# One graph network kernel on Trainium2: additions on GpSimd held until after VectorE's distance operands, a normalisation moved to ScalarE, and another opening and end

## The chip, the core and the metric

The kernel runs on one core of a Trainium2 chip. TensorE (PE; its weight loads are listed as PEld), VectorE (DVE), ScalarE (ACT), GpSimd (POOL) and SyncE (SP) each work through an instruction list of their own; semaphores tie them together. The metric is the device time of one execution in microseconds (us).

## What is computed

32 samples of 256 nodes with 128 features each, all in fp32. Two residual blocks follow one another: a graph convolution, and a block with a convolution over the nodes, a message pass weighted by feature distance, and a GRU cell.

```python
h = relu(layernorm(x))                              # over the 128 features
d = adj.sum(axis=1) ** -0.5
x = x + (d[:, :, None] * adj * d[:, None, :]) @ (h @ weight) + bias
h = relu(layernorm(x))                              # input of the second block
c = relu(bn1(conv1d(h.T, conv1_w)))                 # 1 tap
x_conv = relu(bn2(conv1d(c, conv2_w)) + h.T).T      # 17 taps over the nodes
s = h @ w_se.T + b_se                               # 3 features of a node
dist = |s|^2[:, None] + |s|^2[None, :] - 2 s @ s.T
msg = relu(h @ w_msg.T + b_msg)
x_nmp = (exp(-dist) * adj) @ msg
gi = concat(x_conv, x_nmp) @ w_ih.T + b_ih;  gh = h @ w_hh.T + b_hh
r, z = sigmoid(gi_r + gh_r), sigmoid(gi_z + gh_z)
n = tanh(gi_n + r * gh_n)
x = x + (1 - z) * n + z * h
```

## The kernel before

**Tiling.** The samples go in 16 pairs (PAIRS). A pair's tile has 4 blocks (TILES) of 128 nodes by 128 features, or transposed 128 features by 512 columns (two samples of 256). Exact fp32 products are made of three matmuls of rounded parts (hi*hi, hi*lo, lo*hi: lines 328 to 330), so most operands exist as `_hi` (made by ScalarE) and `_lo` (made by VectorE or GpSimd).

**Order.** Nothing schedules the work: the file holds one hand-written list for each engine, an opening that brings the first three pairs under way, and then `sweep`, which runs `step(h)` for h = 2 to 17, the same code with `exists` and `q = h % 2` as its only switches. In step h the pairs at different stages overlap: pair h+2 is loaded, its adjacency transposed (L341, `transpose_adj`) and its rows measured; pair h+1 gets its first layer (`aggregate` L351, `project` L360, `residual0` L846, row statistics L814 to L829, normalisation L859, `transpose_h` L366, hT); pair h its first convolution, distance operands (L882 to L898), distances, messages (L472); pair n = h-2 its 17 taps and its gates; pair h-3 its way back (`transpose_y` L372) and out. The 17 taps cost the pair's two samples the `own_conv` (odd steps, L409, 60 matmuls) and `shared_conv` (even steps, L437, 63 matmuls), which are cut into pieces, `conv(0, 14)` and so on, and laid between TensorE's other work.

**The instructions that the change touches.**
- GpSimd in a step: `split_c1` (L1238, c1_lo of the first convolution's result c1), `add_pairs` (L1227, L1229, L1232, sums of neighbouring rows of c1), both from the moment c1 is there; `root_x1` (L1178, rstd1 of pair h+1 by a power), `bias_x` (L1173), in odd steps `split_sums` (L1246), then `root_x` (L1165 to L1169, roots, scale and shift of pair h+2).
- VectorE in a step: gate work of pair h-3, the distance operands (`distance_operands`, tile k_node, L882 to L898), `message_bias` L1008, `residual0` L846 and `measure_x1`, in odd steps `join` L1041 (the sum cr of both halves of the taps), `norm_x1` L859, `mask` L1000 (kernel times adjT), statistics of pair h+2, xc_lo L1124, hT_lo L865, nmp_lo L1004, gates.
- ScalarE in a step: the gates' tanh, c1 in two parts (`first_layer_rows`: c1_hi L673, c1 L675), copies out of PSUM, exp L695, xc_hi L666, adjT L631, hT_hi L779, hT L787, h0 (`relu_h0` L637, four ACTIVATE operations with one scale and one shift per row).
- TensorE waits in a step: `transpose_h` for xn1 (from L859), the first product with hT for hT_hi and hT_lo, `transpose_k` L452 for k_node, `transpose_y` for the new state (L987).
- The last two steps, h = 16 and 17, run the same code with only pairs 13 to 15 left in it, then a tail turns the last pair's state back (L613) and adds it.

The normalisation before is one VectorE operation a block:

```python
last = dve.tensor_scalar(xn1[:, t, :], RES[d][:, t, :], mean1[:, t:t + 1], rstd1[:, t:t + 1],
                         ALU.subtract, ALU.mult)
```

## Time and profile before

| | |
|---|---|
| median of 3 runs (lowest to highest) | 454.48 us (453.49 to 455.05) |
| the profiled execution | 453.31 us, of which the profile's span is 451.5 |
| TensorE busy | 386.4 us (86%), 2376 matmuls |
| VectorE busy | 347.7 us (77%) |
| ScalarE busy | 234.1 us (52%) |
| GpSimd busy | 165.2 us (37%) |
| mean granted TensorE clock | 0.961 |

The span begins with the first instruction and ends with the last; the 1.8 us that the execution took beside it are start and end of the program. The opening lasts until about 75 us of the span, the steps h = 2 to 15 until about 413, and the last two steps and the tail the remaining 38. In the rows a time is the start in us of the span, then the duration, the engine, the line, the operation, output <- inputs, the tile, and, in brackets, how long the engine had been idle and what released it.

### The profile page before, as it was taken

What the parts mean: (1) busy time and instruction counts of PE and PEld (TensorE: products, weight loads), DVE (VectorE), ACT (ScalarE), POOL (GpSimd) and SP (SyncE); (2) the same over time, 40 slices, a digit from 0 to 9 for tenths busy, and PEclk for the clock granted to TensorE, in tenths of its full rate; (3) what the DMA queues carried; (4) which work ended last, traced back from release to release, by engine and by line L of the source; (5) the groups of instructions that cost most, each with busy time, mean ns of one, the idle gap of its engine ahead of it and who ended that gap; (6) DMA issues with size and microseconds to landing.
All of it is one profiled execution on the core that took longest, in us unless ns stands there. A gap on an engine that the chain in (4) does not pass through costs nothing.

```text
span 451.5 us, 7082 instructions
## 1 busy us (share of the span) xinstructions
PE 386.4 (86%) x2376; PEld 340.0 (75%) x2376; DVE 347.7 (77%) x844; ACT 234.1 (52%) x513; POOL 165.2 (37%) x174
## 2 busy tenths in 40 slices
PE   6737747998899979998999979998999899987975
PEld 6536736978797968878797969787797879775953
DVE  3698396969796987979796979789796979684353
ACT  3426754575556545566556546554557554642132
POOL 3657324336243353343243533345333524140000
PEclk9986976999999999999999999999999999999888
DMA  6700202003030200303030302102030000000000
GB/s 214 246 1 1 70 0 71 3 0 94 0 96 0 72 23 1 94 1 94 1 93 0 93 0 62 31 27 66 1 94 0 25 0 25 0 25 0 25 23 23
DMA packets 26938, 19.15 MB, mean 42 GB/s; under 512 B 1440, under 2 KB 26656, under 8 KB 26784
## 3 DMA queue, kind: packets, MB, share of 16 engines
q1 hardware_dynamic: 26096, 18.55, 13.7%
q10 hardware_dynamic: 816, 0.27, 0.2%
q8 instruction: 14, 0.23, 0.2%
q14 instruction: 12, 0.10, 0.1%
HBM read 14.62 MB, written 4.19 MB: 42 GB/s over the span
## 4 chain that ended last, share of the span: by engine, by line
DVE 50%; PE 26%; issue 10%; ACT 8%; POOL 3%; DMA 1%; DVEq 0%; POOLq 0%; SPq 0%
DVE xn L859 6%; DVE stats L814 5%; PE psum L328 5%; PE psum L437 4%; PE psum L330 4%; PE psum L329 4%; DVE kern L1000 4%; DVE stretch_b L1015 3%; PE psum L409 3%; DVE RES L846 3%; POOL rstd L1178 3%; DVE stretch_a L1133 2%; DVE stretch_a L1137 2%; ACT stretch_a L798 2%; ACT stretch_a L657 2%
## 5 line engine op out<-in xcount | busy, mean ns | idle before, releaser
L1238 POOL TENSOR_TENSOR c_lo<-c,c_hi 128x512 fp32r<-128x512 f32 x16 | 26.1, 1631 | 77.9 <-ACT c L675 77.8
L1165 POOL TENSOR_TENSOR roots<-powers,minus_half 128x8 f32<-128x8 f32 x16 | 26.8, 1674 | 59.2 <-DVE powers L829 44.4
L1178 POOL TENSOR_TENSOR rstd<-power,minus_half 128x4 f32<-128x4 f32 x16 | 21.8, 1360 | 59.5 <-DVE power L829 59.5
L1004 DVE TENSOR_TENSOR nmp_lo<-psum,nmp_hi 128x512 fp32r<-128x512 f32 x16 | 11.1, 691 | 40.4 <-ACT nmp_hi L702 40.4
L328 PE MATMUL psum<-hT_hi,w_hi 128*128 128x512 f32 x64 | 29.4, 460 | 12.8 <-DVE hT_lo L865 12.8
L1246 POOL TENSOR_TENSOR sums_lo<-sums,sums_hi 128x650 fp32r<-128x650 f32 x16 | 24.9, 1558 | 38.2 <-ACT sums_hi L661 38.2
L637 ACT ACTIVATE h<-X,shift,scale 128x128 f32<-128x128 f32 x64 | 26.3, 483 | 22.0 <-POOL shift L1169 22.0
L685 ACT ACTIVATE kL<-psum 32x256 fp32r<-32x256 f32 x32 | 12.0, 376 | 48.7 <-PE psum L452 48.2
L472 PE MATMUL psum<-kern,msg 128*128 128x256 f32 x128 | 32.1, 396 | 4.8 <-DVE kern L1000 4.8
L859 DVE TENSOR_SCALAR xn<-RES,mean,rstd 128x128 f32<-128x128 f32 x48 | 30.3, 692 | 5.6 <-POOL rstd L1178 5.6
L351 PE MATMUL psum<-adjT,h 128*128 128x256 f32 x128 | 30.5, 381 | 3.6 <-ACT h L637 3.6
L472 PEld LDWEIGHTS psum<-kern,msg 128*128 128x128 f32 x128 | 25.2, 198 | 9.2 <-issue 5.1
L437 PE MATMUL psum<-sums_hi,w_hi 128*128 128x256 f32 x168 | 30.0, 297 | 0.0
L437 PE MATMUL psum<-sums_hi,w_lo 128*128 128x256 f32 x168 | 28.6, 289 | 0.0
L351 PEld LDWEIGHTS psum<-adjT,h 128*128 128x128 f32 x128 | 23.1, 190 | 6.8 <-ACT h L637 4.3
L631 ACT ACTIVATE adjT<-psum 128x256 f32<-128x256 f32 x64 | 23.6, 381 | 8.5 <-PE psum L341 8.4
L437 PE MATMUL psum<-sums_lo,w_hi 128*128 128x256 f32 x168 | 27.6, 289 | 0.0
L328 PEld LDWEIGHTS psum<-hT_hi,w_hi 128*128 128x128 f32 x64 | 12.4, 194 | 20.2 <-DVE hT_lo L865 16.2
L1000 DVE TENSOR_TENSOR kern<-kern,adjT 128x512 f32<-128x512 f32 x32 | 20.6, 682 | 8.6 <-ACT kern L695 8.6
L409 PE MATMUL psum<-c_hi,w_hi 128*128 128x256 f32 x160 | 24.6, 305 | 2.7 <-ACT c_hi L673 2.7
L330 PE MATMUL psum<-hT_lo,w_hi 128*128 128x512 f32 x64 | 26.1, 408 | 0.0
L329 PE MATMUL psum<-hT_hi,w_lo 128*128 128x512 f32 x64 | 26.0, 407 | 0.0
(150 smaller groups left out, 1130.4 us busy)
## 6 DMA issues: line engine op xcount, KB each, us to landing
ADJ<-in_adj SPq DMA_DIRECT2D x32, 256.0 KB, 3.1
X<-in_x SPq DMA_DIRECT2D x15, 256.0 KB, 3.7
out_y<-stretch_a SPq DMA_DIRECT2D x15, 256.0 KB, 2.3
stretch_a<-in_w SPq DMA_DIRECT2D x1, 1088.0 KB, 7.6
w_f<-in_wih SPq DMA_DIRECT2D x1, 384.0 KB, 4.6
X<-in_x ACTq DMA_DIRECT2D x1, 256.0 KB, 4.2
out_y<-stretch_a SPq DMA_DIRECT2D x2, 128.0 KB, 1.8
w_f<-in_whh SPq DMA_DIRECT2D x1, 192.0 KB, 3.9
```

Source lines behind the costliest of these rows:

```text
L328: pe.matmul(out, lh, rh, start=first, stop=False)
L329: pe.matmul(out, ll, rh, start=False, stop=False)
L330: return pe.matmul(out, lh, rl, start=False, stop=last)
L351: last = pe.matmul(out[:, b * N:(b + 1) * N], h0[:, b * NT + mt, :], adjT[d][:, b, mt, :], start=mt == 0, stop=mt == NT - 1)
L409: last = pe.matmul(ps_own[p][:, z * N:(z + 1) * N].rearrange("p (g j) -> p g j", g=4), w(w_lo if part == 1 else w_hi, OWN + ((z * 2 + p) * ...
L437: last = pe.matmul(out.rearrange("p (g j) -> p g j", g=4), w(w_lo if part == 1 else w_hi, at + t * P), sums_parts[part == 2][:, signal, :, ...
L472: last = pe.matmul(ps_nmp[:, b * N:(b + 1) * N], msg[:, b * NT + mt, :], edges[:, b, mt, :], start=mt == 0, stop=mt == NT - 1)
L637: last = act.activation(h0[:, t, :], X[q][:, t, :], ACT.Relu, scale=scale0[:, t:t + 1], bias=shift0[:, t:t + 1])
L859: last = dve.tensor_scalar(xn1[:, t, :], RES[d][:, t, :], mean1[:, t:t + 1], rstd1[:, t:t + 1], ALU.subtract, ALU.mult)
L1000: dve.tensor_tensor(edges[:, b], kern[:, b], adjT[d][:, b], ALU.mult).then_inc(edges_ready, 1)
L1165: pool.tensor_tensor(roots0[q][:], powers0[:], minus_half[:], ALU.pow).then_inc(roots0_ready, 1)
L1178: pool.tensor_tensor(rstd1[:], power1[:], minus_half[:, 0, :], ALU.pow).then_inc(rstd1_ready, 1)
```

## The change

The file's lines move down by 5 to 73. Six things change.

1. **Held additions.** GpSimd's `split_c1` and `add_pairs` wait for `k_node_ready` 7*(h+1), the last instruction of VectorE's `distance_operands` of the step. c1 gets two buffers, and ScalarE's `first_layer_rows` becomes `c1_parts` with a switch for each of its parts.
2. **hT ahead of xc.** ScalarE writes hT before xc_hi, VectorE hT_lo before xc_lo.
3. **The normalisation of the residual rows** in the steps is four ScalarE operations (`norm_x1`, L734, Identity with scale rstd1 and bias shift1) in place of four on VectorE. GpSimd makes shift1 (L1351, mean1 * rstd1, mean1 now with its sign turned). In the opening it stays on VectorE. On VectorE `measure_x` moves ahead of the mask, and in odd steps `join` behind the statistics.
4. **TensorE's list.** Six matmuls of the taps stand before `transpose_y`; `aggregate` takes h0 in halves; in step 16 `transpose_y` comes after 30 pieces of the taps; messages(1) go into step 2.
5. **The opening** is laid out anew: GpSimd makes the eight small vectors of weights and biases (which wait for the load of `cols` and `bse`) before the roots of pair 0 instead of after; pair 1's x plus bias goes into the buffer of msg; on TensorE `own_conv(1)` is cut in other pieces, `aggregate(2)`, `project(2)` and `transpose_h(2)` come earlier.
6. **The end.** Step 17 goes. Its gates are written out (`last_gates`), into PSUM banks that are free by then, with 15 matmuls of three gates ahead of the first wait; VectorE and ScalarE get a tail of their own that works on the last pair in halves.

The diff, cut to its core ("..." marks what is left out):

```diff
@@ TensorE, step(h)
+                    if is_first(n):
+                        messages(1)
...
-                if exists(h - 3):
-                    if exists(h):
-                        pe.wait_ge(c1_ready, h + 1)
+                conv(0, 6)
+                if exists(h - 3) and exists(h):
+                    pe.wait_ge(c1_ready, h + 1)
                     transpose_y(h - 3)
-                conv(0, 14)
+                conv(6, 14)
...
+                if exists(h - 3) and not exists(h):
+                    transpose_y(h - 3)
                 conv(30, 46)
@@ TensorE, after the steps
+                product(ps_ghn_last, weight(WHH + g), hp, True, True).then_inc(ghn_done, 1)
+                product(ps_r_last, weight(WHH + r), hp, True, False)
+                product(ps_r_last, weight(WIH + 3 * P + r), mp, False, False)
+                product(ps_z_last, weight(WHH + z), hp, True, False)
+                product(ps_z_last, weight(WIH + 3 * P + z), mp, False, False)
+                pe.wait_ge(n_in_ready, LAST)
+                product(ps_gin, weight(WIH + 3 * P + g), mp, True, False)
+                transpose_y(LAST - 1)
+                pe.wait_ge(xc_hi_ready, PAIRS)
+                pe.wait_ge(xc_lo_ready, PAIRS)
...
@@ ScalarE
+            def norm_x1(n, d):
+                act.wait_ge(shift1_ready, n - 2)
+                for t in range(TILES):
+                    last = act.activation(xn1[:, t, :], RES[d][:, t, :], ACT.Identity, scale=rstd1[:, t:t + 1],
+                                          bias=shift1[:, t:t + 1])
+                last.then_inc(xn1_ready, 1)
@@ ScalarE, step(h)
+                if exists(h + 1):
+                    norm_x1(h + 1, (d + 1) % 4)
                 if exists(h + 2):
                     copy_adj(h + 2, (d + 2) % 4)
...
-                if q == 0 and exists(n):
-                    split_xc(n)
                 if exists(h + 1):
                     act.activation(hT[:, (d + 1) % 4], ps_hT, ACT.Relu).then_inc(hT_ready, 1)
+                if exists(n):
+                    split_xc(n)
@@ VectorE, step(h)
                     residual0(h + 1, 1 - q, (d + 1) % 4)
-                    measure_x1(h + 1, (d + 1) % 4)
-                if q == 1 and exists(n):
-                    join(h - 1, n, 1)
+                    measure_rows(h + 1, (d + 1) % 4)
+                    combine_rows(h + 1)
...
-                if exists(h + 1):
-                    norm_x1(h + 1, (d + 1) % 4)
@@ GpSimd, opening
             pool.wait_ge(dve_prep, 1)
-            root_x(0, 0)
-            pool.wait_ge(weights_in[0], 32)
-            bias_x(0, 0)
             pool.wait_ge(weights_in[3], 32)
...
             pool.tensor_scalar(gate_bias[:, 2:3], cols[:, HH_N:HH_N + 1], 0.5, None, ALU.mult).then_inc(vectors_ready, 2)
+            root_x(0, 0)
+            pool.wait_ge(weights_in[0], 32)
+            bias_x(0, 0)
+            bias_x(1, 1, msg)
             root_x(1, 1)
@@ GpSimd, step(h)
                 if exists(h):
+                    pool.wait_ge(k_node_ready, 7 * (h + 1))
                     split_c1(h, q)
-                    add_pairs(h)
+                    add_pairs(h, q)
                 if exists(h + 1):
                     root_x1(h + 1)
+                    pool.wait_ge(rstd1_ready, h + 2)
+                    pool.tensor_tensor(shift1[:], mean1[:], rstd1[:], ALU.mult).then_inc(shift1_ready, 1)
```

The lists of three engines at the places that matter. VectorE in step 3, an odd one, from the normalisation of pair 4 to the lo parts, before:

```order
163 L859 TENSOR_SCALAR xn<-RES,mean,rstd 128x128 x4
164 L1000 TENSOR_TENSOR kern<-kern,adjT 128x512 x2
165 L814 BN_STATS stats<-X 128x6 x4
166 L820 TENSOR_TENSOR parts<-stats 128x4x2
167 L821 TENSOR_TENSOR parts<-stats 128x4
168 L823 TENSOR_SCALAR mean<-parts 128x4
169 L824 SCALAR_TENSOR_TENSOR parts<-parts 128x4
170 L826 TENSOR_SCALAR parts<-parts 128x4
171 L829 TENSOR_TENSOR powers<-parts 128x4
172 L1015 SCALAR_TENSOR_TENSOR stretch_b<-psum,bn_scale,hT 128x512 x2
173 L1124 SCALAR_TENSOR_TENSOR xc_lo<-stretch_b,xc_hi 128x512
174 L865 SCALAR_TENSOR_TENSOR hT_lo<-psum,hT_hi 128x512
```

The same stretch after (stretch_b is cr and its halves, parts and powers the statistics of pair 5):

```order
162 L869 BN_STATS stats<-X 128x6 x4
163 L1051 TENSOR_TENSOR kern<-kern,adjT 128x512 x2
164 L875 TENSOR_TENSOR parts<-stats 128x4x2
165 L876 TENSOR_TENSOR parts<-stats 128x4
166 L878 TENSOR_SCALAR mean<-parts 128x4
167 L879 SCALAR_TENSOR_TENSOR parts<-parts 128x4
168 L881 TENSOR_SCALAR parts<-parts 128x4
169 L884 TENSOR_TENSOR powers<-parts 128x4
170 L1097 TENSOR_TENSOR stretch_b<-stretch_b 128x4x128
171 L1071 SCALAR_TENSOR_TENSOR stretch_b<-psum,bn_scale,hT 128x512 x2
172 L915 SCALAR_TENSOR_TENSOR hT_lo<-psum,hT_hi 128x512
173 L1055 SCALAR_TENSOR_TENSOR xc_lo<-stretch_b,xc_hi 128x512
```

The normalisation has left the list, the first statistics stand before the mask, the join behind them, and hT_lo before xc_lo. ScalarE in the same step, from the exp to h0, before:

```order
69 L695 ACTIVATE kern<-psum 128x512 x2
70 L666 ACTIVATE xc_hi<-stretch_b 128x512
71 L661 ACTIVATE sums_hi<-sums 128x5x2x65
72 L631 ACTIVATE adjT,powers<-psum 128x256 x4
73 L779 ACTIVATE hT_hi<-psum 128x512
74 L782 ACTIVATE stretch_a<-psum,gate_bias 128x512
75 L787 ACTIVATE hT<-psum 128x512
76 L637 ACTIVATE h<-X,shift,scale 128x128 x4
```

and after:

```order
71 L728 ACTIVATE kern<-psum 128x512 x2
72 L692 ACTIVATE sums_hi<-sums 128x5x2x65
73 L734 ACTIVATE xn<-RES,shift,rstd 128x128 x4
74 L661 ACTIVATE adjT,powers<-psum 128x256 x4
75 L823 ACTIVATE hT_hi<-psum 128x512
76 L826 ACTIVATE stretch_a<-psum,gate_bias 128x512
77 L829 ACTIVATE hT<-psum 128x512
78 L697 ACTIVATE xc_hi<-stretch_b 128x512
79 L667 ACTIVATE h<-X,shift,scale 128x128 x4
```

The four operations on xn stand before the copies of adjT, and xc_hi has gone behind hT. TensorE around the last `transpose_y` (the state of pair 14) before, where it opens step 17:

```order
597 L329 MATMUL psum<-xc_hi,w_lo 128x512
598 L330 MATMUL psum<-xc_lo,w_hi 128x512
599 L372 MATMUL psum<-ident,stretch_a 128x128 x4
600 L328 MATMUL psum<-hT_hi,w_hi 128x512
601 L329 MATMUL psum<-hT_hi,w_lo 128x512
```

and after, where it stands behind the products of the last pair that need only hT and the messages (nmp):

```order
630 L333 MATMUL psum<-nmp_hi,w_hi 128x512
631 L334 MATMUL psum<-nmp_hi,w_lo 128x512
632 L335 MATMUL psum<-nmp_lo,w_hi 128x512
633 L377 MATMUL psum<-ident,stretch_a 128x128 x4
634 L333 MATMUL psum<-xc_hi,w_hi 128x512
635 L334 MATMUL psum<-xc_hi,w_lo 128x512
636 L335 MATMUL psum<-xc_lo,w_hi 128x512
```

Eighteen matmuls of the last pair have come ahead of the turn of pair 14, and nine with xc stay behind it.

## Rows read from the trace of the kernel before

**Rows 1.** TensorE's waits, 93 to 372 us: waiter <- releaser: us, times, longest

```profile
PE psum L328 <- DVE hT_lo L865: 11.3, 12, 1.1
PE psum L366 <- DVE xn L859: 9.5, 6, 1.6
```

**Rows 2.** Windows: length, busy PE, PEld, DVE, ACT, POOL, PEclk, DMA share, GB/s

```profile
245.90:295.30 49.40, 45.68 (x292) 40.55 (x291) 41.52 (x102) 28.33 (x63) 19.92 (x20) 1.00 0.14 42
437.20:440.60 3.40, 3.40 (x9) 2.38 (x8) 2.07 (x3) 1.21 (x2) 0.00 (x0) 0.50 0.27 77
```

**Rows 3.** Timeline of TensorE in an odd step, 246 to 272 us

```profile
251.41 1.05 PE L360 MATMUL psum<-w,xn 128*128 128x128 f32 x8
...
261.56 0.66 PE L366 MATMUL psum<-ident,xn 128*128 128x128 f32 x4 [1.60 <-DVE xn L859]
...
267.69 0.50 PE L328 MATMUL psum<-hT_hi,w_hi 128*128 128x512 f32 x1 [0.96 <-DVE hT_lo L865]
```

**Rows 4.** Timeline of VectorE in the same step

```profile
249.23 1.44 DVE L886 CAST k_node<-feats 128x48 fp32r<-128x48 f32 x1
...
253.62 1.12 DVE L846 SCALAR_TENSOR_TENSOR RES<-psum,roots,xb 128x128 f32<-128x128 f32 x4
...
256.40 1.08 DVE L1041 TENSOR_TENSOR stretch_b<-stretch_b 128x512 f32<-128x512 f32 x1
258.27 3.24 DVE L859 TENSOR_SCALAR xn<-RES,mean,rstd 128x128 f32<-128x128 f32 x4 [0.79 <-POOL rstd L1178]
```

**Rows 5.** Timeline of GpSimd in the same step

```profile
249.08 1.55 POOL L1238 TENSOR_TENSOR c_lo<-c,c_hi 128x512 fp32r<-128x512 f32 x1 [3.91 <-ACT c L675]
...
252.32 0.48 POOL L1232 TENSOR_TENSOR sums<-sums 128x130 f32<-128x130 f32 x1
256.56 1.67 POOL L1178 TENSOR_TENSOR rstd<-power,minus_half 128x4 f32<-128x4 f32 x1 [3.76 <-DVE power L829]
...
266.49 0.61 POOL L1169 TENSOR_TENSOR shift<-mean,scale 128x4 f32<-128x4 f32 x1
```

**Rows 6.** VectorE in the opening: statistics of pair 2, distance operands of pair 0

```profile
28.01 1.50 DVE L824 SCALAR_TENSOR_TENSOR parts<-parts 128x4 f32<-128x4 f32 x1
...
37.68 0.20 DVE L886 CAST k_node<-feats 128x48 fp32r<-128x48 f32 x1
```

**Rows 7.** Two lines in one step: durations ns min/median/max, first and last start

```profile
L637 ACT ACTIVATE h<-X,shift,scale x4: 478/478/492, 267.1 to 268.3; 128x128 f32<-128x128 f32 x4
L859 DVE TENSOR_SCALAR xn<-RES,mean,rstd x4: 334/821/1500, 258.3 to 261.2; 128x128 f32<-128x128 f32 x4
```

**Rows 8.** Timeline of the last steps: TensorE's waits and VectorE's last join

```profile
395.62 0.63 PE L372 MATMUL psum<-ident,stretch_a 128*128 128x128 f32 x4 [1.62 <-DVE stretch_a L987]
...
399.48 0.41 PE L452 MATMUL psum<-ident,k_node 128*128 128x128 f32 x2 [1.53 <-DVE k_node L898]
...
417.14 1.12 PE L372 MATMUL psum<-ident,stretch_a 128*128 128x128 f32 x4 [3.12 <-DVE stretch_a L987]
...
436.20 0.66 PE L372 MATMUL psum<-ident,stretch_a 128*128 128x128 f32 x4 [3.11 <-DVE stretch_a L987]
...
437.50 1.08 DVE L1041 TENSOR_TENSOR stretch_b<-stretch_b 128x512 f32<-128x512 f32 x1
```

**Rows 9.** Opening: one load with us to landing, and timelines of GpSimd and TensorE

```profile
bse<-in_bse ACTq DMA_DIRECT2D x1, 1.5 KB, 6.8
...
7.74 1.66 POOL L1165 TENSOR_TENSOR roots<-powers,minus_half 128x8 f32<-128x8 f32 x1 [6.27 <-ACT adjT L631]
...
11.27 0.25 POOL L1190 TENSOR_SCALAR bn_scale<-cols 128x2 f32<-128x2 f32 x1
...
13.58 0.23 POOL L1208 TENSOR_SCALAR gate_bias<-cols 128x1 f32<-128x1 f32 x1
...
40.62 4.13 PE L409 MATMUL psum<-c_hi,w_hi 128*128 128x256 f32 x20 [2.69 <-ACT c_hi L673]
...
70.83 3.75 PE L472 MATMUL psum<-kern,msg 128*128 128x256 f32 x8 [4.75 <-DVE kern L1000]
```

More of the change, by code:

```diff
@@ L161, in build_program @@
         hT_lo = sb("hT_lo", [P, 4, COLS], F32R)
-        c1 = sb("c1", [P, 2, C1ROW])
+        c1 = [sb(f"c1_{q}", [P, 2, C1ROW]) for q in range(2)]
         c1_hi = sb("c1_hi", [P, 4, 4, ROW], F32R)
@@ L254, in sweep @@
                     step(i + d, d)
-            for h in range(4 + steady, PAIRS + LAG):
+            for h in range(4 + steady, PAIRS + LAG - 1):
                 step(h, h % 4)
@@ L521, in _ @@
             messages(0)
+            transpose_h(2)
+            pe.wait_ge(hT_lo_ready, 3)
             transpose_k(1)
@@ L524, in _ @@
             distances(1)
-            transpose_h(2)
-            pe.wait_ge(nmp_lo_ready, 1)
-            messages(1)
             def step(h, d):
@@ L607, in _, with last_gates @@
             sweep(pe, step)
+            def last_gates():
+                r, z, g = 0, P, 2 * P
+                q = LAST % 2
+                hp = (hT_hi[:, LAST % 4], hT_lo[:, LAST % 4])
+                cp, mp = (xc_hi[:], xc_lo[:]), (nmp_hi[q][:], nmp_lo[q][:])
+                product(ps_ghn_last, weight(WHH + g), hp, True, True).then_inc(ghn_done, 1)
[8 more added lines that the diff above has]
+                pe.wait_ge(xc_lo_ready, PAIRS)
+                product(ps_r_last, weight(WIH + r), cp, False, True).then_inc(r_done, 1)
+                product(ps_z_last, weight(WIH + z), cp, False, True).then_inc(z_done, 1)
+                product(ps_gin, weight(WIH + g), cp, False, True).then_inc(gin_done, 1)
+            last_gates()
             for b in range(2):
@@ L1000, in mask, with split_xc @@
                     dve.tensor_tensor(edges[:, b], kern[:, b], adjT[d][:, b], ALU.mult).then_inc(edges_ready, 1)
+            def split_xc(n):
+                dve.wait_ge(xc_hi_ready, n + 1)
+                dve.scalar_tensor_tensor(out=xc_lo[:], in0=cr, scalar=0.0, in1=xc_hi[:].bitcast(F32),
+                                         op0=ALU.max, op1=ALU.subtract).then_inc(xc_lo_ready, 1)
             def split_nmp(n, q):
@@ L1111, in step @@
                 if exists(h + 2):
-                    measure_x(h + 2, q)
                     combine_x(h + 2)
+                if q == 1 and exists(n):
+                    join(h - 1, n, 1)
                 if q == 1 and exists(h):
@@ L1139, in _ @@
             sweep(dve, step)
-            dve.wait_ge(tanh_z_ready, PAIRS)
-            dve.scalar_tensor_tensor(out=h_part[:], in0=tanh_z[:], scalar=1.0, in1=hT[:, LAST % 4],
-                                     op0=ALU.add, op1=ALU.mult).then_inc(h_part_ready, 1)
-            dve.wait_ge(h_part_ready, PAIRS)
+            h_share(LAST - 1, (LAST - 1) % 4)
+            mix(LAST - 1)
+            join(PAIRS, LAST, 1)
+            split_xc(LAST)
+            finish(LAST - 1, 1 - LAST % 2, (LAST - 1) % 4)
+            dve.wait_ge(half_ghn_ready, PAIRS)
+            dve.wait_ge(tanh_r_ready, PAIRS)
+            dve.scalar_tensor_tensor(out=rg[:], in0=tanh_r[:], scalar=1.0, in1=half_ghn[:],
+                                     op0=ALU.add, op1=ALU.mult).then_inc(rg_ready, 1)
+            dve.wait_ge(rg_ready, PAIRS)
+            dve.wait_ge(gin_done, PAIRS)
             for b in range(2):
                 c = slice(b * N, (b + 1) * N)
+                dve.tensor_tensor(n_in[:, c], ps_gin[:, c], rg[:, c], ALU.add).then_inc(n_in_ready, 1)
+            dve.wait_ge(tanh_z_ready, PAIRS)
+            for b in range(2):
+                c = slice(b * N, (b + 1) * N)
+                dve.scalar_tensor_tensor(out=h_part[:, c], in0=tanh_z[:, c], scalar=1.0, in1=hT[:, LAST % 4, c],
+                                         op0=ALU.add, op1=ALU.mult).then_inc(h_part_ready, 1)
                 dve.wait_ge(n_ready, PAIRS + b)
```

191 lines of the change are left out of this document (110 added, 81 removed).

## The prediction, as it was put on record before the result

> **What bounds the kernel now.** I read the page's busy times first: TensorE works 86% of the span, so it is the engine to follow, but 65 us of it are idle. The waits of TensorE say where. Between 93 and 372 us, the twelve steps in which every stage is filled, they are two lines: the products with hT wait for VectorE's hT_lo (12 times, 11.3 us) and in the odd steps the turn of the rows waits for VectorE's xn1 (6 times, 9.5 us), 20.8 us in all [rows 1]. The window over one pair of steps says the same: 49.40 us long, TensorE busy 45.68 at full granted clock [rows 2]. So a pair of steps can't go under some 45.9 us while TensorE's list stays as it is, and 3.5 us of each pair hang on VectorE's chain from the first layer's result to hT_lo. VectorE itself works 41.52 of the 49.40 us and ScalarE 28.33 [rows 2].
>
> The timeline of an odd step shows that chain. TensorE ends the projection at 252.46 (251.41 + 1.05); VectorE starts the residual only at 253.62, 1.16 us late, because its distance operands took long: the CAST of k_node needed 1.44 us [rows 3, 4] where the same instruction took 0.20 us in the opening [rows 6]. It ended at 250.67, when GpSimd's c1_lo ended (249.08 + 1.55 = 250.63) [rows 4, 5]. Then statistics, the power on GpSimd (1.67), and four normalisations in 3.24 us, of which single ones took 334 to 1500 ns [rows 4, 5, 7]: GpSimd's xb and sums_lo ran beside them. xn1 was there at 261.51, TensorE had stood 1.60 us and began at 261.56, and hT_lo, behind the statistics of the next pair and xc_lo, cost another 0.96 [rows 3].
>
> **The change part by part, steps.** (1) The held additions take the stall off the distance operands: 1.44 - 0.20 = 1.24 us for the CAST alone [rows 4, 6], enough for the residual to start when the projection ends, 252.5. The additions then start at about 250.3 and take 3.72 us as before (249.08 to 252.80 [rows 5]), to 254.1. They now lie beside the residual and the statistics. (2) From the residual's start to the power's was 2.94 us (253.62 to 256.56 [rows 4, 5]), so the power would start at 255.45. It took 1.67 beside VectorE's join [rows 4, 5], which no longer stands there; I allow 1.0 to 1.67 (down to 1.0 as an estimate, since the join of 1.08 may have held it up by up to that). (3) The new shift is one small GpSimd product as L1169, 0.61 us at most there [rows 5]; I allow 0.2 to 0.6. (4) Four ScalarE operations with scale and bias on 128x128: the nearest row is h0's, 478 to 492 ns each, started 0.4 us apart, 1.7 us for the four (267.1 to 268.3 + 0.48) [rows 7]. That gives xn1 between 258.4 and 259.4, and TensorE, with its waits gone so far, asks for it at 261.56 - 1.60 = 259.96 [rows 3]. Slack 0.5 to 1.5 us, so the 9.5 us go. (5) VectorE loses 3.24 us of normalisation in this step and gains nothing; hT_lo stands one instruction further ahead, as xc_lo is now behind it. TensorE asks for hT_lo at 267.69 - 0.96 - 1.60 = 265.1 [rows 3]; VectorE, 3.2 + 1.2 us less loaded and released by ScalarE's hT_hi some 1.5 us after the turn at 260, can have it at about 263. The 11.3 us go too. xc is needed some 1.5 us behind hT (six matmuls); it now waits for one more ScalarE copy (hT, of the class of 0.7 us) ahead of it, and its join has the 4 us that VectorE has gained. (6) ScalarE takes on 1.7 us a step: 28.33 + 3.4 of 46 us, 69%, no bound. Its copies of adjT stand behind the new operations; TensorE's next need of adjT is a step away, which hides them. (7) GpSimd's list is longer by one small product; held additions put `root_x1` behind k_node_ready, and c1_lo comes some 1.2 us later, while TensorE reads it a step later. (8) Six matmuls of the taps ahead of `transpose_y` and h0 in halves only move waits that are at nought in these rows. Steps: -20.8 us.
>
> By the rows alone I take step (1) as whole. Whether the residual, which now runs beside the additions, is held up by them none of these rows shows; its bounds are nought and a stall of the CAST's kind (1.24), and I take nought, since it reads only one SBUF tile beside PSUM, not two as the operations of the second case.
>
> **Opening.** GpSimd's first roots ran at 7.74; now the eight small vectors stand ahead, and they wait for bse, which takes 6.8 us to land [rows 9]. The vectors ran from 11.27 to 13.81, 2.5 us [rows 9]; estimated from that the roots of pair 0 come at about 11.1, 3.4 us later. Against it stand the same 2.5 us taken out of the path to pair 1's roots, and the reordered lists: TensorE waited 2.69 us for c1_hi at 40.62, and 4.75 us at 70.83 for the masked kernel of pair 1 [rows 9], now asked for later, since step 2's first convolution and messages' inputs stand ahead of it. VectorE's work up to there (weights' lo parts, two masks) isn't less, so not all of the 4.75 comes back. I take -4, with bounds from +3.4 (the delay stands, nothing regained) to -7.4 (both waits gone).
>
> **End.** The four waits of the last steps are 1.62 + 1.53 + 3.12 + 3.11 = 9.4 us [rows 8]. The first two are VectorE's lateness and go with it (held additions). The third goes because 30 pieces of taps now fill it, the fourth because 18 matmuls of the last pair do (in the half-clock window 3.40 / 9 = 0.38 us each [rows 2], so 0.19 at full clock: 3.4 us). Behind each of the last two TensorE ran at a granted clock of 0.50, the level of 1.2 GHz, for 3.4 us (one of the two stretches: [rows 2]); without the idle time ahead, up to 1.7 us each come back, some 3. New waits: in step 15 six matmuls of the taps now stand ahead of `transpose_y` and ask for c1_hi while ScalarE still has the gates of pair 12 ahead of it (0.9, an estimate of some half of the 1.62 that the same place waits now), and xc of the last pair, which now follows the mix and a join of 1.08 [rows 8] on VectorE (1.1). I take -9.4 - 3 + 0.9 + 1.1 = -10.4; bounds -7 and -12.4.
>
> **The sum.** -20.8 - 4 - 10.4 = -35.2 on a span of 451.5: 416.3. The profiled execution took 453.31, 1.8 beside its span, so 418.1; it lay 1.2 under the median of the runs (454.48), so 419.3, rounded 419.
>
> **The rivals.** *Second case: the collision moves.* VectorE's statistics are short operations on two SBUF operands, and one of them (L824) took 1.50 us in the opening [rows 6], beside a c1_lo on GpSimd. If the held additions are still running when the statistics begin (254.1 against 254.4 by the working above, little room), these stall, xn1 and hT_lo come up to 1.2 to 1.5 us later than worked out, and what is above the slack of 0.5 to 1.5 becomes a wait, some 0.7 us in each of 13 steps: +9, 428. For it: that row and the narrow room. Against it: L1041, also on two SBUF tiles, took 1.08 us beside the 1.67 us power as well as with GpSimd idle near the end [rows 4, 5, 8].
>
> The Trainium skill ("SBUF — State Buffer", section "Who interferes with whom") states that VectorE and GpSimd share a pair of SBUF ports as an exclusive lock, that a VectorE operation with two SBUF inputs or in a two-port mode (a cast, a tensor_scalar) contends with a GpSimd instruction that reads SBUF, and that the loser blocks until the other ends. The CAST that ended with c1_lo agrees [rows 4, 5]; by that rule the residual and the row statistics' first pass, with one SBUF input, pass freely beside the additions, and only the combining steps behind them, or the shift beside the mask, can stall, which is this second case: 428.
>
> *Third case: the opening loses.* The 3.4 us of late roots stand and the wait at 70.83 stays: 419 + 4 + 3.4 = 426.
>
> *Fourth case, slower: ScalarE's four operations wait for GpSimd as VectorE's did.* The place is xn1 in every step; the price, up to 1500 ns each [rows 7], 6 us for four in place of 1.7, so xn1 comes 4.3 us later, less 1.0 of slack (the middle of 0.5 to 1.5): 3.3 in each of 14 steps, +46, 465. It decides from about 0.7 us an operation ((1.7 + 1.0) / 4), where the slack is used up, and the change ends slower than before from about 1.3, where 14 steps lose the 35 us again. Against it: the four h0 operations, 478 to 492 ns [rows 7], although GpSimd works close by. The same section of the Trainium skill says that ScalarE never waits for that port; the h0 row agrees.
>
> *Fifth case: no effect on the chain.* If VectorE's stall had another cause than the additions, the change would still take 3.24 us off VectorE, and the end would still be shortened: 419 + 11 (half of the steps' gain) = 430.
>
> **Chances.** First case (TensorE back to back in the steps) 0.62, at 412 to 424; second 0.18, at 424 to 433; third 0.09, at 424 to 428; fifth 0.07, at 428 to 440; fourth 0.04. The range takes the first three nearly whole: 411 to 431. A difference of under 0.3% (1.4 us) is what a measurement of this kernel can't tell from none. Faster by more: 0.95, everything but the fourth case and a little of the fifth; within: 0.01; slower: 0.04.
>
> **What would show it.** In the profile after: pairs of steps 45.9 us apart (49.4 before); no line of xn or hT_lo among TensorE's waits; the CAST of k_node at 0.2 us in the steps; the residual at the projection's end; four operations of 0.48 us on ScalarE; the combining steps at 0.17 us; TensorE's wait of 4.75 at 70.83 us gone or much shorter; TensorE's four waits at the end under 1.2 us each. The forecast is wrong if the steps' pair stays over 47 us, which row says why: long statistics (second case) or long operations on ScalarE (fourth). It is wrong by the opening if step 2 begins no earlier than before, at about 75 us.

## The result, and the profile after

The changed kernel takes 410.76 us in the median (408.96 to 411.87), against 454.76 for the kernel before on the same chip: a ratio of 0.903, with an interval of 0.899 to 0.907. It is faster by some 44 us; 419 had been forecast, with 411 as the lower end. The profiled execution took 409.95 us, its span is 408.1. The page's busy times and its chain:

```profile
span 408.1 us, 7123 instructions
...
PE 373.5 (92%) x2376; PEld 338.9 (83%) x2376; DVE 302.9 (74%) x796; ACT 252.9 (62%) x565; POOL 167.0 (41%) x187
...
PE 79%; DVE 9%; POOL 5%; issue 2%; ACT 2%; DMA 2%; ACTq 0%; DVEq 0%; POOLq 0%
```

And the chain of the kernel before:

```profile
DVE 50%; PE 26%; issue 10%; ACT 8%; POOL 3%; DMA 1%; DVEq 0%; POOLq 0%; SPq 0%
```

The chain of work that ended last ran through VectorE for half of the span before; now TensorE has 79% of it. TensorE's 2376 matmuls are the same ones, and are drawn 13 us shorter (386.4 before). That is the first hint of what the prediction missed.

The steps. Between 75 and 360 us no row names a wait of TensorE, so [rows 1] have no counterpart. A window over a pair of steps, columns as in [rows 2]:

```profile
184.59:228.90 44.31, 44.31 (x293) 40.84 (x292) 34.89 (x94) 31.01 (x72) 20.35 (x22) 1.00 0.16 48
```

44.31 us a pair, TensorE busy throughout. Where the 44 us came from can be read off the timelines at the aggregates (pair 3's, in step 2, and pair 15's, in step 14). Of the changed kernel:

```profile
73.99 0.81 PE L356 MATMUL psum<-adjT,h 128*128 128x256 f32 x3
...
339.48 0.81 PE L356 MATMUL psum<-adjT,h 128*128 128x256 f32 x3
```

and of the kernel before, in the same form:

```profile
76.42 0.81 PE L351 MATMUL psum<-adjT,h 128*128 128x256 f32 x3
...
371.90 0.81 PE L351 MATMUL psum<-adjT,h 128*128 128x256 f32 x3
```

| stretch | before | after | gain | forecast |
|---|---|---|---|---|
| opening, to pair 3's aggregate | 76.4 | 74.0 | 2.4 | 4 |
| twelve steps, to pair 15's | 295.5 | 265.5 | 30.0 | 20.8 |
| the rest, with the end | 79.6 | 68.6 | 11.0 | 10.4 |

Opening and end came out near their terms. The steps gave 9 us more than all the waits that were to be had there.

The chain that was forecast for an odd step, in an odd step of the profile after. VectorE (start, duration, line):

```profile
230.67 0.19 DVE L936 CAST k_node<-feats 128x48 fp32r<-128x48 f32 x1
...
233.84 1.12 DVE L901 SCALAR_TENSOR_TENSOR RES<-psum,roots,xb 128x128 f32<-128x128 f32 x4 [0.47 <-PE psum L365]
...
238.60 1.25 DVE L875 TENSOR_TENSOR parts<-stats 128x8 f32<-128x8 f32 x1
...
239.96 1.33 DVE L878 TENSOR_SCALAR mean<-parts 128x4 f32<-128x4 f32 x1
...
244.76 0.70 DVE L915 SCALAR_TENSOR_TENSOR hT_lo<-psum,hT_hi 128x512 fp32r<-128x512 f32 x1
```

ScalarE, GpSimd and TensorE in the same step:

```profile
238.17 1.65 ACT L734 ACTIVATE xn<-RES,shift,rstd 128x128 f32<-128x128 f32 x4
```

```profile
236.78 1.02 POOL L1259 TENSOR_TENSOR rstd<-power,minus_half 128x4 f32<-128x4 f32 x1 [1.37 <-DVE power L884]
237.88 0.25 POOL L1351 TENSOR_TENSOR shift<-mean,rstd 128x4 f32<-128x4 f32 x1
238.09 1.73 POOL L1254 TENSOR_TENSOR xb<-X,rows 128x512 f32<-128x512 f32 x1
239.78 1.49 POOL L1325 TENSOR_TENSOR sums_lo<-sums,sums_hi 128x650 fp32r<-128x650 f32 x1
```

```profile
232.75 1.05 PE L365 MATMUL psum<-w,xn 128*128 128x128 f32 x8
233.64 0.38 PE L457 MATMUL psum<-ident,k_node 128*128 128x128 f32 x2
...
240.85 0.60 PE L371 MATMUL psum<-ident,xn 128*128 128x128 f32 x4
...
245.61 0.59 PE L333 MATMUL psum<-hT_hi,w_hi 128*128 128x512 f32 x1
```

The CAST takes 0.19 us, the residual begins as the projection ends (233.80), xn1 is there at 239.82, 1.0 us ahead of its turn. hT_lo ends at 245.46, just 0.15 ahead of the product that needs it. The combining steps of the next pair's statistics (L875 and L878, 0.17 us each where they ran free at 235.91 and 236.19 in the same step) took 1.25 and 1.33 us, each ending as a GpSimd operation ended (xb at 239.82, sums_lo at 241.27). So the collision did move, and stopped just short of costing anything.

### The profile page after: what moved, and what is told of

Its sections match the earlier page's. It is cut to its first block, busy times and chain, and to the rows that moved or that the text cites. A ratio compares the mean times of both kernels' runs of the same rounds, so it can differ in the third digit from the quotient of the medians.

```text
span 408.1 us, 7123 instructions
## 1 busy us (share of the span) xinstructions
PE 373.5 (92%) x2376; PEld 338.9 (83%) x2376; DVE 302.9 (74%) x796; ACT 252.9 (62%) x565; POOL 167.0 (41%) x187
## 4 chain that ended last, share of the span: by engine, by line
PE 79%; DVE 9%; POOL 5%; issue 2%; ACT 2%; DMA 2%; ACTq 0%; DVEq 0%; POOLq 0%
PE psum L442 15%; PE psum L414 13%; PE psum L333 8%; PE psum L334 8%; PE psum L335 8%; PE psum L477 7%; PE psum L356 6%; PE psum L365 3%; PE psum L389 3%; PE psum L346 3%; PE psum L467 2%; DMA bse<-in_bse 2%; PE psum L377 2%; POOL roots L1246 1%; PE psum L371 1%
## 5 line engine op out<-in xcount | busy, mean ns | idle before, releaser
L1317 POOL TENSOR_TENSOR c_lo<-c,c_hi 128x512 fp32r<-128x512 f32 x16 | 24.9, 1557 | 100.9 <-DVE k_node L948 100.9
L1246 POOL TENSOR_TENSOR roots<-powers,minus_half 128x8 f32<-128x8 f32 x16 | 30.8, 1924 | 23.0 <-ACT adjT L661 14.0
L356 PE MATMUL psum<-adjT,h 128*128 128x256 f32 x128 | 32.1, 396 | 3.3 <-ACT h L667 3.3
L477 PE MATMUL psum<-kern,msg 128*128 128x256 f32 x128 | 30.9, 385 | 1.7 <-DVE kern L1051 1.7
L442 PE MATMUL psum<-sums_hi,w_lo 128*128 128x256 f32 x168 | 29.8, 288 | 0.0
L1259 POOL TENSOR_TENSOR rstd<-power,minus_half 128x4 f32<-128x4 f32 x16 | 16.3, 1017 | 32.1 <-DVE power L884 32.1
L414 PE MATMUL psum<-c_hi,w_hi 128*128 128x256 f32 x160 | 27.3, 316 | 1.7 <-issue 0.9
L414 PEld LDWEIGHTS psum<-c_hi,w_hi 128*128 128x128 f32 x160 | 23.1, 206 | 2.9 <-issue 1.6
L1051 DVE TENSOR_TENSOR kern<-kern,adjT 128x512 f32<-128x512 f32 x32 | 22.9, 755 | 2.6 <-ACT kern L728 2.6
L742 ACT ACTIVATE nmp_hi<-psum 128x512 fp32r<-128x512 f32 x16 | 9.5, 596 | 24.4 <-PE psum L335 22.3
```

Source lines behind the costliest of these rows:

```text
L356: last = pe.matmul(out[:, b * N:(b + 1) * N], h0[:, b * NT + mt, :], adjT[d][:, b, mt, :], start=mt == 0, stop=mt == NT - 1)
L414: last = pe.matmul(ps_own[p][:, z * N:(z + 1) * N].rearrange("p (g j) -> p g j", g=4), w(w_lo if part == 1 else w_hi, OWN + ((z * 2 + p) * ...
L442: last = pe.matmul(out.rearrange("p (g j) -> p g j", g=4), w(w_lo if part == 1 else w_hi, at + t * P), sums_parts[part == 2][:, signal, :, ...
L477: last = pe.matmul(ps_nmp[:, b * N:(b + 1) * N], msg[:, b * NT + mt, :], edges[:, b, mt, :], start=mt == 0, stop=mt == NT - 1)
L1246: pool.tensor_tensor(roots0[q][:], powers0[:], minus_half[:], ALU.pow).then_inc(roots0_ready, 1)
L1317: pool.tensor_tensor(c1_lo[:, :, 2 * q:2 * q + 2, 2:2 + QPH], c1[q][:, :, C1PAD:C1PAD + N].rearrange("p b (j f) -> p f b j", f=4), c1_hi[: ...
```

## The experiments

Pairs of steps are measured in one profiled run of each kernel, as a fifth of the time from pair 4's aggregate to pair 14's; "listed" is TensorE's idle time in the same stretch, a pair. Every ratio is to the kernel before on the same chip. Four runs that leave the steps as they are in the changed kernel (the four under "Opening and end") gave 44.28 to 44.30 us a pair, so that a difference of 0.1 us is clear of the run to run spread.

| kernel | ratio (interval) | pair of steps | listed |
|---|---|---|---|
| before | 1 | 49.50 | 3.75 |
| after | 0.903 (0.899 to 0.907) | 44.31 | 0.00 |
| before, with the hold alone | 0.967 (0.961 to 0.973) | 47.32 | 2.02 |
| after, hold undone | 0.928 (0.922 to 0.933) | 46.33 | 1.32 |
| after, normalisation back on VectorE | 0.925 (0.919 to 0.932) | 46.28 | 1.51 |
| after, both undone | 0.960 (0.955 to 0.966) | 48.95 | 3.74 |
| after, xc ahead of hT | 0.909 (0.904 to 0.913) | 44.76 | 0.22 |
| after, turn ahead of the taps | one run | 44.51 | 0.00 |
| after, 4 reductions added | one run | 47.79 | 2.65 |
| after, 6 reductions added | one run | 51.29 | 5.18 |

### Where the 9 us more came from: added delays

Theory 1: a stop of TensorE costs more than the idle time which the profile lists for it. Theory 2: the reordering made TensorE's own list shorter. The delay is put in front of hT_lo in each step:

```diff
+                    dve.wait_ge(hT_ready, h + 2)
+                    dve.wait_ge(hT_lo_ready, h + 1)
+                    for pad in pads:
+                        dve.tensor_reduce(pad[:], ps_hT.rearrange("p (t c) -> p t c", t=TILES), mybir.AxisListType.X, ALU.add)
                     split_h(h + 1, (d + 1) % 4)
```

> The changed kernel with four reductions (128x512 out of PSUM into four numbers, some 0.6 us each, 2.4 us in all) put ahead of hT_lo on VectorE in every step; results unchanged. In the changed kernel hT_lo is 0.1 us ahead of TensorE's need in odd steps and 1.5 in even ones, so TensorE is stopped for some 2.3 us in an odd and 0.9 in an even step. Theory 1 (hidden stall: a stop costs more than the idle time that the profile lists, because that counts only from the drawn end of the last matmul, some 0.35 us after the next one could have started): a pair of steps goes from 44.3 to about 47.5 us, while the listed waits for hT_lo add up to only some 2.5 a pair, so the pair grows by about 0.7 more than the waits say. Theory 2 (TensorE's list itself became shorter by the reordering, and the waits were priced rightly): the pair grows by just the listed waits, within 0.1.

A pair went from 44.31 to 47.79 us, by 3.48; the listed waits are 2.65. TensorE's list is that of the changed kernel, and yet 0.83 us a pair are not in the list, over two stops at hT_lo (and one of 0.1 us at xc, in the even step). Two of its rows, of an even and an odd step (in brackets the idle time):

```profile
236.30 0.50 PE L334 MATMUL psum<-hT_hi,w_hi 128*128 128x512 f32 x1 [0.57 <-DVE hT_lo L916]
...
260.83 0.51 PE L334 MATMUL psum<-hT_hi,w_hi 128*128 128x512 f32 x1 [1.95 <-DVE hT_lo L916]
```

The odd steps grew by 2.31 us on the mean (24.24 against 21.93) for 1.99 listed, the even ones, with two stops each, by 1.17 for 0.67.

> As with four reductions a step, now six: 3.7 us. Theory 1 (hidden stall): the listed waits grow by as much as the pair of steps does from four to six reductions (about 2.4 us, 1.2 a step), and the difference of pair and listed waits stays where it was, some 0.8 us above the changed kernel's. If the hidden part were a share of each wait and not a fixed piece, it would grow with them, to about 1.5.

Of this run only a part speaks for the theory without a second effect. In the one of its odd steps that kept the full granted clock (254.47 to 279.84, 25.37 us) the step grew by 3.44 for a listed 3.12, in an even one (177.29 to 201.68, 24.39) by 2.01 for 1.75: 0.3 us unlisted for long stops as for short ones, a fixed piece. The average over five pairs, 51.29, has more in it (it lies 1.8 above 44.31 and its listed 5.18, where 0.8 had been expected), because the other four odd steps lost the clock too, which no theory had foreseen:

```profile
221.90:225.00 3.10, 3.07 (x7) 2.48 (x8) 0.57 (x1) 0.04 (x1) 0.00 (x0) 0.50 0.00 0
201.68:228.55 26.87, 23.70 (x146) 21.23 (x145) 21.33 (x52) 15.18 (x36) 10.68 (x11) 0.94 0.14 40
```

Behind a stop of 3.17 us the granted clock was 0.50 for 3.1 us, and the step 26.87 us long, 1.5 longer than the odd step that kept it.

What the piece is shows in two rows of each kernel. The messages (eight matmuls) before, in the odd step of [rows 3], whose last row, at 267.69, is the first matmul behind them:

```profile
264.84 1.89 PE L472 MATMUL psum<-kern,msg 128*128 128x256 f32 x8
```

and after, where nothing is waited for:

```profile
266.43 1.89 PE L477 MATMUL psum<-kern,msg 128*128 128x256 f32 x8
267.97 0.59 PE L333 MATMUL psum<-hT_hi,w_hi 128*128 128x512 f32 x1
```

Eight matmuls are drawn 1.89 us long either way, but the next can start 1.54 us after the first of them. From start to start the stop is 267.69 - 264.84 - 1.54 = 1.31 us; the list says 0.96, as it begins to count at the drawn end. The other 0.35 us stand under PE as busy; 0.09 of them come back in the next distance. Short waits show hardly at all: from the projection's start to k_node's turn it took 1.11 us before, with 0.06 listed (too little for a row to name it), and takes 0.89 now (232.75 to 233.64). Before:

```profile
276.80 1.05 PE L360 MATMUL psum<-w,xn 128*128 128x128 f32 x8
277.91 0.44 PE L452 MATMUL psum<-ident,k_node 128*128 128x128 f32 x2
```

In all, 49.50 - 3.75 lies 1.44 us above 44.31.

> The changed kernel with the turn of the state ahead of the first taps in the steps, as TensorE's list had it before. Theory 1: TensorE is kept full by other things and the order gives next to nothing, the pair of steps grows by under 0.3 us (the new state is there 0.8 us ahead of the turn now, the turn comes 0.9 us earlier). Theory 2 (TensorE's list saved what the waits did not): the pair grows by about 1 us.

```diff
-                conv(0, 6)
                 if exists(h - 3) and exists(h):
                     pe.wait_ge(c1_ready, h + 1)
                     transpose_y(h - 3)
-                conv(6, 14)
+                conv(0, 14)
```

44.51 against 44.31 us: the place of the turn is worth 0.2 a pair, without any listed idle time. So much of the 1.44 us is Theory 2's. The rest is Theory 1's, and this run settles it: with the turn put back, TensorE's list over a pair of steps is that of the kernel before, and the two traces can be laid side by side, matmul by matmul (292 of them). From pair 10's aggregate to pair 12's the distance from one start to the next is the same within 0.02 us except at five places, each a stop of the kernel before, and at the matmul behind each:

| stop | start to start, longer by | listed | next distance |
|---|---|---|---|
| k_node, odd step | 0.23 | 0.07 | +0.06 |
| xn, odd step | 1.76 | 1.60 | +0.06 |
| hT_lo, odd step | 1.31 | 0.96 | -0.09 |
| k_node, even step | 0.22 | 0.06 | +0.06 |
| hT_lo, even step | 1.38 | 1.03 | -0.09 |

That is 4.90 us for 3.72 listed. A stop costs 0.2 to 0.3 us more than its listed time, 1.2 us a pair; with the 0.2 of the turn this is the 1.44. The other changes of the list (h0 in halves, hT's products) make no difference in the steps.

### The parts of the change, alone and undone

> The kernel before with one line more: GpSimd's additions wait for the distance operands. Theory (the stalls on VectorE's chain are what stops TensorE): VectorE loses 2.2 us a step, the residual starts 1.1 us earlier, TensorE's waits for hT_lo go, that for xn1 shrinks; a pair of steps falls by 2.9 to 4.2 from 49.5 us, the time to 429 to 436 us. Rival (the collision only moves, to the statistics or the normalisation): a pair falls by less than 1 us, the time stays above 447.

```diff
                 if exists(h):
+                    pool.wait_ge(k_node_ready, 7 * (h + 1))
                     split_c1(h, q)
```

One line in the kernel before gives 2.18 of the 5.19 us a pair, and a third of the whole gain in time (0.967). The direction holds, the size does not: 2.9 to 4.2 had been expected. The waits that stayed, between 95 and 345 us:

```profile
PE psum L328 <- DVE hT_lo L865: 6.3, 11, 1.0
PE psum L366 <- DVE xn L859: 4.0, 5, 0.9
```

In its odd steps the normalisation still took 3.24 us beside GpSimd's xb and sums_lo, as before. And of the 2.2 us that the distance operands gave back, only half could move the residual: VectorE then stood 1.09 us until the projection ended, which is what bounds its start from there on.

> The changed kernel without the hold: GpSimd's additions start as soon as c1 is there. Theory: the distance operands take 2.2 us longer again; 0.5 us of it is slack ahead of the residual, 1.0 to 1.5 ahead of xn1, 0.1 (odd) to 1.5 (even) ahead of hT_lo, so a pair of steps grows by about 1.3 us, the time to about 418 us (414 to 424). Rival (with the normalisation gone from VectorE the hold is no longer needed): within 2 us of the changed kernel, 411.

Undoing the hold costs 2.0 us a pair (0.928). The theory's direction was right, its size (1.3) too small. The CAST of the twelve steps, and TensorE's waits from 95 to 345 us:

```profile
L936 DVE CAST k_node<-feats x12: 1437/1453/1456, 94.1 to 349.2; 128x48 fp32r<-128x48 f32 x12
```

```profile
PE psum L457 <- DVE k_node L948: 5.6, 11, 0.8
PE psum L333 <- DVE hT_lo L915: 1.4, 4, 0.4
PE psum L371 <- ACT xn L734: 0.7, 2, 0.3
```

The CAST is back at 1.45 us (0.19 in the changed kernel), and the first to be late is k_node itself, not the chain behind it: VectorE's operands come out after TensorE wants to turn them.

> The changed kernel with the steps' normalisation back on VectorE (four operations behind the statistics of the rows, shift1 on GpSimd gone). Theory: 1.4 us a step if free, up to 3 beside GpSimd's xb; xn1 is still in time, hT_lo is not: some 2.4 us late in odd steps and 1 in even ones, a pair of steps 47.5 to 49 us, the time 430 to 440 us. Rival (the hold alone does it): hT_lo in time, the time within 3 us of the changed kernel.

```diff
@@ ScalarE and GpSimd: norm_x1 and shift1 go; VectorE, step(h)
+                if exists(h + 1):
+                    norm_x1(h + 1, (d + 1) % 4)
                 if exists(h + 2):
                     measure_x(h + 2, q)
```

2.0 us a pair (0.925), all of it in odd steps (23.9 against 21.93); the even ones stayed at 22.37. Of 36 normalisations on one tile form the median is 338 ns, the longest 1515, so most ran free:

```profile
L907 DVE TENSOR_SCALAR xn<-RES,mean,rstd x36: 332/338/1515, 105.0 to 339.2; 128x128 f32<-128x128 f32 x36
```

```profile
PE psum L333 <- DVE hT_lo L913: 6.7, 5, 1.4
PE psum L371 <- DVE xn L907: 0.9, 5, 0.2
```

hT_lo is late in odd steps and in time in even ones, as its room (0.15 and 1.5 us) had it. The 430 to 440 us forecast for it were too many, since the even steps' 1 us did not come.

> The changed kernel with both undone, the hold and the normalisation on ScalarE; hT ahead of xc, TensorE's list, opening and end stay. Each undone alone cost 2.0 us a pair of steps. If the two add up (one chain, VectorE's): 48.3 us a pair and some 435 us. If one covers the other (the hold is of no use once VectorE is late anyway): 46.5 to 47, 424. If it goes back to the full 49.5 us, hT ahead of xc and the list have no part in the gain.

Both undone: 48.95 us a pair, 4.64 above the changed kernel, where the two single ones add up to 3.99. They add up and a little more, as one chain on one engine would whose slack is used up. 0.55 us a pair are left to the kernel before. By remainder they are the share of hT ahead of xc and of TensorE's list, whose turn alone is worth 0.2.

> The changed kernel with xc_hi ahead of hT on ScalarE and xc_lo ahead of hT_lo on VectorE again. hT_lo comes 0.6 us later: in odd steps, where it has 0.1 us of room, TensorE stops some 0.5 us, in even steps (1.5 us of room) not at all. Theory: a pair of steps 44.8 to 45.0 us, the time 3 to 5 us above the changed kernel. Rival (the order of the two does not matter now): within 1 us of it.

44.76 us a pair, 0.45 more; every odd step has a listed stop of 0.2 to 0.3 us at hT_lo and a true one of 0.5 (22.41 against 21.93). In the ratio (0.909) the intervals still overlap; in the steps' starts the difference is plain. It lies just under what the theory said (44.8), and is once more double what the list says.

### Opening and end

> The changed kernel with the turn of pair 14's state ahead of the 18 matmuls of the last gates, as it stood before. Theory: TensorE stops some 3 us there, some of it at half clock afterwards, while its later wait for xc (1.0 us) goes: the tail behind the last aggregate grows by 2 to 4.5 us from 68.6. Rival (the end of the chain is VectorE's, and the products only fill the time): under 1 us.

The rest behind pair 15's aggregate took 72.2 us in place of 68.6. TensorE's row, and the clock behind it:

```profile
392.70 0.68 PE L377 MATMUL psum<-ident,stretch_a 128*128 128x128 f32 x4 [3.15 <-DVE stretch_a L1038]
```

```profile
392.70:396.00 3.30, 3.30 (x11) 2.73 (x12) 0.97 (x2) 1.20 (x2) 0.00 (x0) 0.58 0.00 0
```

3.6 us, within the 2 to 4.5: the stop of 3.15 is that of [rows 8], with the half clock behind it, less the 1.03 us for xc. The time itself (0.908) shows 2 us of it, with intervals that overlap; the opening of a run varies by more than that, as the next experiment tells.

> The changed kernel with GpSimd's roots and bias of pair 0 ahead of the eight small vectors again, which alone wait for bse. In the changed kernel the roots start at 10.9 us, here they could at about 7.7. Theory (the delay is handed through the whole opening): the first aggregate 2 to 3 us earlier than 14.2, and so the opening, the time about 2.5 us lower. Rival (it is regained behind the opening's later stops, on k_node above all): first aggregate earlier, the third at 74 us as in the changed kernel, no gain.

```diff
             pool.wait_ge(dve_prep, 1)
+            root_x(0, 0)
+            pool.wait_ge(weights_in[0], 32)
+            bias_x(0, 0)
             pool.wait_ge(weights_in[3], 32)
...
-            root_x(0, 0)
-            pool.wait_ge(weights_in[0], 32)
-            bias_x(0, 0)
             bias_x(1, 1, msg)
```

0.892 (0.887 to 0.896): undoing this part of the change makes the kernel faster, 406.7 us. Pair 3's aggregate is at 71.0 in place of 74.0. The first aggregate begins at 10.71; in the changed kernel, with the clock behind it (PEclk, third from the right):

```profile
14.23 3.75 PE L356 MATMUL psum<-adjT,h 128*128 128x256 f32 x8 [3.30 <-ACT h L667]
```

```profile
14.20:18.00 3.80, 3.75 (x8) 2.49 (x8) 1.72 (x6) 2.09 (x10) 2.98 (x3) 0.50 0.50 151
```

The changed kernel waits 3.30 us there for h0, which waits for the roots, for the vectors, and for bse (6.6 us to landing). Behind the wait the granted clock is 0.50, the level of 1.2 GHz, and the eight matmuls take 3.75 us. It does not do so each time. The run with the hold undone and the run with the normalisation back on VectorE have the same code up to there; their stops for the load of the adjacency (ADJ) and for h0, first with the hold undone:

```profile
9.16 1.28 PE L346 MATMUL psum<-ident,ADJ 128*128 128x128 f32 x8 [0.79 <-DMA ADJ<-in_adj]
12.63 1.97 PE L356 MATMUL psum<-adjT,h 128*128 128x256 f32 x8 [2.19 <-ACT h L667]
```

and with the normalisation back:

```profile
9.56 1.29 PE L346 MATMUL psum<-ident,ADJ 128*128 128x128 f32 x8 [2.27 <-DMA ADJ<-in_adj]
12.92 3.75 PE L356 MATMUL psum<-adjT,h 128*128 128x256 f32 x8 [2.07 <-ACT h L667]
```

The first kept a granted clock of 1.00 there, and its pair 3's aggregate came at 70.4. In the second the clock was at 0.50, behind two stops of over 2 us, and pair 3's aggregate came at 74.0, though its first aggregate began only 0.29 us later. So it is in all nine profiled runs whose opening makes the vectors first and is otherwise unchanged: the two that kept the clock (the other is the run with the turn first, 12.86) have pair 3's aggregate at 70.4 and 70.7, no later than the 71.0 with the roots first, and the seven that lost it (12.92 to 14.94) have it at 73.9 to 75.2. The theory is right in the time, then, but its reason does not hold as it stands: where the clock was kept, the late roots cost nothing by pair 3's aggregate, so the 3 us are not just the delay handed through. What an earlier root is worth by itself stays open, as the run with the roots first lost the clock one aggregate later.

> The changed kernel with another order in the opening: VectorE makes the distance operands of pair 1 right behind the first mask instead of behind hT_lo of pair 2 and nmp_lo of pair 0, ScalarE takes h0 of pair 3 behind hT of pair 2. In the changed kernel TensorE stops 7.4 us there for k_node (57.3 to 64.75). Theory: it goes on at about 59.5 to 60.5, when hT_lo of pair 2 has left the bank, the opening and the time fall by 4 to 5 us. Rival (the next waits, for the mask of pair 1 and the lo parts of the weights, take its place): under 1.5 us.

```diff
             mask(0, 0)
+            distance_operands(1)
             difference_sums()
             split_h(2, 2)
             split_nmp(0, 0)
-            distance_operands(1)
```

0.897 (0.893 to 0.902); from pair 2's aggregate to pair 3's it took 30.6 us in place of 31.8: the rival was right. The stop of 7.41 us for k_node became 1.95, and two others grew:

```profile
60.12 0.44 PE L457 MATMUL psum<-ident,k_node 128*128 128x128 f32 x2 [1.95 <-DVE hT_lo L915]
64.15 1.19 PE L467 MATMUL psum<-kR,kL 128*128 128x256 f32 x4 [3.59 <-ACT kR L718]
...
70.15 3.60 PE L477 MATMUL psum<-kern,msg 128*128 128x256 f32 x8 [1.79 <-DVE kern L1051]
```

> The changed kernel with both openings' edits (roots of pair 0 ahead of the vectors; distance operands of pair 1 early) and two more that take away the waits which came in their place: ScalarE copies the operands of pair 1 ahead of the sums and of the weights' hi parts, VectorE masks pair 1 ahead of the weights' lo parts. Theory: 3 us from the roots, 1.3 from the operands, up to 3 from the two new ones (TensorE's 3.6 us for the copies and 1.8 for the mask shrink): the third aggregate at 67 to 69 us instead of 74, the time 403 to 406 us. Rival (a further wait takes their place, for the lo parts of the weights in step 2): the roots' 3 us alone, 407.

Both edits, and ScalarE's copies and VectorE's mask of pair 1 put ahead of the work on weights: 404.97 us, 0.888 (0.884 to 0.891), the fastest of all kernels here, ahead of the changed one's 0.903. Pair 3's aggregate is at 66.6. Some 2 us are given back in step 2, where a new stop stands:

```profile
70.39 0.72 PE L442 MATMUL psum<-sums_hi,w_hi 128*128 128x256 f32 x4 [1.84 <-POOL sums_lo L1325]
```

GpSimd's sums had come to lie beside VectorE's lo parts of the weights, and both were long (sums_lo 2.28 us; the first two lo parts 1.90 and 1.92, in the changed kernel 1.21 and 1.34).

## Why the prediction was right or wrong

**What bounds the kernel: right.** VectorE's chain to xn1 and hT_lo stopped TensorE. The hold and the normalisation each carry 2.0 us a pair, and with both undone 4.64 of the 5.19 us are gone.

**The floor: wrong, and this is the step that failed.** "So a pair of steps can't go under some 45.9 us while TensorE's list stays as it is", and from it "Steps: -20.8 us". The busy time of a window (45.68) was taken for the work in it, and the listed waits for all that could be won. The same matmuls take 44.31 us a pair when nothing stops them. Each stop carries 0.2 to 0.3 us that the list puts under busy time, the two stops a pair at k_node were almost invisible, and the new place of the turn saves 0.2 us where the prediction had step (8) move only waits that are at nought. By starts a pair lost 5.2 us in the middle of the steps, and over all of them six pairs at 5.0 are the 30.0 us measured, where 20.8 had been counted: 9.2 us too few, more than the 8.2 by which the sum (418.1) missed the profiled time. The range's lower end could not hold the result: with the steps at -20.8 and both other terms at their best bounds, -7.4 and -12.4, the sum still comes to some 414.

**Steps (1) to (4): right, in size too.** The CAST went from 1.44 to 0.19 us; the residual starts with the projection's end and takes 1.12 us beside the additions, as before without them; the power takes 1.02 of the allowed 1.0 to 1.67, the shift 0.25 of 0.2 to 0.6, the four ScalarE operations 1.65 of the 1.7, 477 to 497 ns each over all 52. xn1 has 1.0 us of room in the step shown, within 0.5 to 1.5, and 0.35 to 1.5 over the steps.

**Step (5): right by the narrowest margin.** hT_lo was to have some 2 us of room; it has 1.5 in even steps and 0.05 to 0.15 in odd ones, since the statistics of the next pair ran against GpSimd (1.25 and 1.33 us where 0.17 are enough). That this cost nothing was luck: with hT_lo later by one operation (xc ahead of hT) TensorE stopped in every odd step.

**The rivals.** The first case, TensorE back to back in the steps, took place, below the 412 to 424 us set for it. **The second case** (the collision moves to the combining steps) thus took place, at the statistics of pair h+2 and not of pair h+1, and cost nothing. The Trainium skill's "SBUF — State Buffer", section "Who interferes with whom", agrees: the two that stalled are of the kinds that it lists, a sum of two SBUF operands and a tensor_scalar, and each ended with the GpSimd operation beside it. **The third case** (the opening loses) did not: the roots' delay stood, but the wait of 4.75 us for the masked kernel shrank to 0.22. **The fourth case** did not occur: no operation of ScalarE's normalisation was longer than 497 ns. **The fifth** is out: with the hold alone VectorE's CAST was free (0.19 us).

**Opening: -2.4 against -4, within its bounds, but on another path.** The delay of the roots was seen; that TensorE would stop for 3.3 us there and go on at half clock was not, nor that the wait for k_node would grow to 7.41 us (2.61 before) where the wait for the masked kernel went. Undoing the delay is worth 0.011 of the ratio. How near -2.4 lies to -4 is in part luck: two runs with this opening kept the clock and would make it some -6.

**End: -11.0 against -10.4, term by term.** The 1.62 became 0.76 for c1_hi (0.9 foreseen), xc of the last pair costs 1.03 (1.1 foreseen), the 1.53 and the two of 3.1 are gone, and from 380 to 403.8 us the granted clock is 1.00. Rows of the two waits:

```profile
361.90 0.98 PE L414 MATMUL psum<-c_hi,w_hi 128*128 128x256 f32 x6 [0.76 <-ACT c_hi L705]
398.65 0.47 PE L333 MATMUL psum<-xc_hi,w_hi 128*128 128x512 f32 x1 [1.03 <-DVE xc_lo L1055]
```

## What to carry to other kernels

Price a stop of TensorE from start to start, less the distance that the same group has where nothing waits; the listed idle time is a lower bound, and a window's busy time contains the tails of every group that was waited behind. Hold one engine's work back until the other's short operations are through: one wait of one line was worth 2 us in 49. And look in the opening for a wait on a load that the first result doesn't need.

## What was not expected of the hardware

A stop of TensorE can have a second price. Behind 3.15, 3.17 and 3.30 us of idle time the granted clock was at 0.50 for some 3 us or more (0.58 in the mean over the first of these stretches). Behind 2.19 us, and once behind 3.12, it stayed at 1.00, but behind another stop of 3.12 in the same run it fell; and in the run with the roots first eight matmuls took 3.64 us behind a stop of 2.06 us, twice their usual time. What decides between them these runs do not tell.

VectorE and GpSimd slow each other where both have long operations. In the experiment with the distance operands first, one of VectorE's lo parts of the weights took 2.06 us (1.21 in the changed kernel) while the sums on GpSimd beside it took 1.94 (0.88). The rows read as turns: w_lo did not end until 1.09 us after GpSimd's xb had ended (64.25), about its usual time, and the sums until 0.81 us after w_lo had (65.34).

```profile
63.28 2.06 DVE L1009 TENSOR_TENSOR w_lo<-stretch_a,w_hi 128x1024 fp32r<-128x1024 f32 x1
```

```profile
62.99 1.26 POOL L1254 TENSOR_TENSOR xb<-X,rows 128x512 f32<-128x512 f32 x1
64.21 1.94 POOL L1306 TENSOR_TENSOR sums<-c 128x264 f32<-128x264 f32 x1
```
